# A decoder block's attention: heads innermost in the stored query scores, stores issued by ScalarE, and loads moved ahead

### What does this kernel compute?

```python
rk = (e @ Wrk + brk).reshape(WIN, nh, hd)
rq = (e @ Wrq + brq).reshape(WIN, nh, hd)
c2c = jnp.einsum('bqhd,bkhd->bhqk', q, k)
qps = jnp.einsum('bnhd,whd->bhnw', q, rk)
c2p = qps[:, :, qi[:, None], relpos]
kps = jnp.einsum('bnhd,whd->bhwn', k, rq)
p2c = kps[:, :, relpos, qi[None, :]]
logits = (c2c + c2p + p2c) / math.sqrt(hd * scale_factor)
...
x = _layernorm(x + _L0_attn_ref(x, ...), axis=-1)
x = _layernorm(x + _L0_xattn_ref(x, ctx_1024, ...), axis=-1)
x = _layernorm(x + _L0_ffn_ref(x, ...), axis=-1)
```

### Which lines change?

Five things change.

1. The scratch and the tiles of the query scores are laid out as [row, position, head] in place of [row, head pair, position, head of the pair]. A row's positions of eight heads are one run in DRAM and in SBUF. ScalarE's copy writes pairs of neighbouring heads, and VectorE's addition reads every eighth element.
2. The two stores of the query scores are issued by ScalarE, after its copy; SyncE keeps the store of the key scores and all loads.
3. The residual input, Wo and its bias are loaded in the attention block, ahead of the slot weights, into tiles on the far side of SBUF.
4. w_down and the second group of context rows are loaded in the join in place of the rounds. The rounds quantise w_down first, then w_gate and w_up.
5. In the rounds ScalarE squares the context rows at the same place in each round.

```diff
-        c_scr = nc.dram_tensor("c2p_scratch", [RING, S, HH // 2, (S + TAIL) * 2], F32, kind="Internal").ap()
+        c_scr = nc.dram_tensor("c2p_scratch", [RING, S, S + TAIL, HH], F32, kind="Internal").ap()
-        c2p = sb("c2p", [S, RING, HH // 2, S, 2])
+        c2p = sb("c2p", [S, RING, S, HH])
...
-                sp.dma_start(c_scr[i, :, :, 2 * S:], c2p[:, i, :, 0:TAIL].rearrange("s h j r -> s h (j r)")).then_inc(s_scr, 16)
+                sp.dma_start(c_scr[i, :, S:], c2p[:, i, 0:TAIL]).then_inc(s_scr, 16)
...
-    PITCH = HP * (S + TAIL) * 2
+    PITCH = (S + TAIL) * HH
-        st_c = sb("c2p_staged", [S, STAGES, HP, 2 * S])
+        st_c = sb("c2p_staged", [S, STAGES, S, HH])
...
-                i, d = v % STAGES, v % RING
-                sp.wait_ge(s_ce, v + 1)
-                after(sp, s_in[d], 96 * (v // RING))
-                sp.dma_start(c_scr[d, 0:CUT, :, 2 * (S - CUT):2 * S], st_c[0:CUT, i, :, 2 * (S - CUT):]).then_inc(s_st[i], 16)
-                sp.dma_start(c_scr[d, CUT:S, :, 0:2 * S], st_c[CUT:S, i]).then_inc(s_st[i], 16)
+                i = v % STAGES
                 sp.wait_ge(s_pe, v + 1)
                 sp.dma_start(p_scr[v], st_p[:, i].rearrange("s h n -> s (h n)")).then_inc(s_st[i], 16)
...
-                first = 2 * (S - 1)
-                sp.dma_start(c2p[0:CUT, d, :, 0:CUT].rearrange("s h j r -> s h (j r)"),
-                             skewed(c, first, PITCH - 2, CUT, [[2 * (S + TAIL), HP], [1, 2 * CUT]])).then_inc(s_in[d], 16)
-                sp.dma_start(c2p[CUT:S, d].rearrange("s h j r -> s h (j r)"),
-                             skewed(c, first + CUT * (PITCH - 2), PITCH - 2, S - CUT,
-                                    [[2 * (S + TAIL), HP], [1, 2 * S]])).then_inc(s_in[d], 16)
+                first, step = HH * (S - 1), PITCH - HH
+                sp.dma_start(c2p[0:CUT, d, 0:CUT].rearrange("s j h -> s (j h)"),
+                             skewed(c, first, step, CUT, [[1, CUT * HH]])).then_inc(s_in[d], 16)
+                sp.dma_start(c2p[CUT:S, d].rearrange("s j h -> s (j h)"),
+                             skewed(c, first + CUT * step, step, S - CUT, [[1, S * HH]])).then_inc(s_in[d], 16)
...
+            sp.dma_start(x_in[:, :], a["x"].rearrange("b s d -> (b s) d").rearrange("(t p) d -> p t d", p=P)).then_inc(s_early, 16)
+            sp.dma_start(wo[:, :, :], a["Wo"].rearrange("(k p) n -> p k n", p=P)).then_inc(s_early, 16)
+            sp.dma_start(bo[:, :], row(a["bo"], P)).then_inc(s_early, 16)
             sp.wait_ge(s_pm, NU)
             for name, t in early.items():
                 sp.dma_start(t, a[name].rearrange("(k p) n -> p k n", p=P)).then_inc(s_early, 16)
-            sp.wait_ge(s_early, 16 * len(early))
+            sp.wait_ge(s_early, 16 * (3 + len(early)))
...
+            act.wait_ge(s_scr, 16 * (B // 2 + RING))
...
-                act.copy(st_c[:, v % STAGES], rel_ps[0:S, :, 0:2 * S]).then_inc(s_ce, 1)
+                act.copy(st_c[:, v % STAGES].rearrange("s e (p r) -> s p e r", r=2),
+                         rel_ps[0:S, :, 0:2 * S].rearrange("s p (e r) -> s p e r", r=2)).then_inc(s_ce, 1)
+
+            def store_c2p(v):
+                if not unit(v):
+                    return
+                i, d = v % STAGES, v % RING
+                act.wait_ge(s_ce, v + 1)
+                after(act, s_in[d], 96 * (v // RING))
+                act.dma_start(c_scr[d, 0:CUT, S - CUT:S], st_c[0:CUT, i, S - CUT:]).then_inc(s_st[i], 16)
+                act.dma_start(c_scr[d, CUT:S, 0:S], st_c[CUT:S, i]).then_inc(s_st[i], 16)
...
                 evac_c2p(t + LEAD)
                 evac(t, 1)
+                store_c2p(t + LEAD)
                 expo(t + 1, 1)
...
-                dve.tensor_tensor(t.rearrange("s (h r) j -> s h r j", r=2),
-                                  log_ps[0:S, q, 0:QUAD].rearrange("s (h r j) -> s h r j", h=2, r=2),
-                                  c2p[:, d, 2 * q:2 * q + 2].rearrange("s h j r -> s h r j"), ALU.add).then_inc(s_add, 1)
+                dve.tensor_tensor(t, log_ps[0:S, q, 0:QUAD].rearrange("s (h j) -> s h j", h=4),
+                                  c2p[:, d, :, quad(q)].rearrange("s j h -> s h j"), ALU.add).then_inc(s_add, 1)
... (join: the loads of bo, x_again and Wo go, and their waits)
             prep.load(sp, 0, 0)
+            sp.wait_ge(prep.s_ctx[0], 16)
+            sp.wait_ge(prep.s_one, 1)
+            prep.load(sp, 1, 1)
+            sp.dma_start(w_dn[:, :, :], a["w_down"].rearrange("(k p) i -> p k i", p=P)).then_inc(s_dn, 16)
+            sp.wait_ge(s_dn, 16)
... (rounds)
-            sp.dma_start(w_dn[:, :, :], a["w_down"].rearrange("(k p) i -> p k i", p=P)).then_inc(s_w, 16)
-
-            prep.load(sp, 1, 1)
...
-                if r:
-                    prep.square(act, rd + 3, 1 - v, r, (3 * v + r + 1) % 2, gg + 1 + v)
+                prep.square(act, rd + 3, 1 - v, r, (3 * v + r + 1) % 2, gg + 1 + v)
...
-                if c < 4:
-                    q, piece = q_gu, w_gu[:, bass.ds(WT * gg + 2 * c, 2)].rearrange("r t d -> r (t d)")
+                if c < 2:
+                    q, piece = q_dn, w_dn[:, gg, c * (I_FF // 2):(c + 1) * (I_FF // 2)]
                 else:
-                    q, piece = q_dn, w_dn[:, gg, (c - 4) * (I_FF // 2):(c - 3) * (I_FF // 2)]
-                dve.wait_ge(s_w, 3 * 16)
+                    q, piece = q_gu, w_gu[:, bass.ds(WT * gg + 2 * (c - 2), 2)].rearrange("r t d -> r (t d)")
+                    dve.wait_ge(s_w, 2 * 16)
```

More of the change, by code:

```diff
@@ L44, with decoder_kernel @@
 NEG = -1.0e30
-def decoder_kernel(nc, a, out, debug=None):
+def decoder_kernel(nc, a, out):
     with ExitStack() as ctx:
@@ L63, in decoder_kernel @@
         x_tok = tok[:, 0:NT * D].rearrange("p (t d) -> p t d", t=NT)
[L64 to L69, removed]
+        with ExitStack() as far:
+            x_in = far.enter_context(nc.sbuf_tensor("x_again", [P, NT, D], F32, side="right"))
+            wo = far.enter_context(nc.sbuf_tensor("wo", [P, KT, D], F32, side="right"))
+            bo = far.enter_context(nc.sbuf_tensor("bo_row", [P, D], F32, side="right"))
+            project_and_attend(nc, a, ident, qk_T, early, x_in, wo, bo, o_tok)
+            x_T = ctx.enter_context(nc.sbuf_tensor("x_T1", [P, KT, T], F32))
+            inner = ctx.enter_context(ExitStack())
             w = SlotWeights(nc, inner)
             prep = Context(nc, a, inner)
-            join_and_fold(nc, a, ident, early, o_tok, x_tok, x_T, w, prep, P, NT)
+            join_and_fold(nc, a, ident, early, o_tok, x_in, wo, bo, x_tok, x_T, w, prep, w_dn, P, NT)
+        with inner:
             rounds(nc, a, ident, x_T, w, prep, w_gu, w_dn)
@@ L174, in row @@
     return v.rearrange("(o n) -> o n", o=1).broadcast_to([parts, v.shape[0]])
[L177 to L182, removed]
 NU = 2 * B
@@ L189, with project_and_attend @@
 CUT = 64
-def project_and_attend(nc, a, ident, qk_T, early, o_tok):
+def project_and_attend(nc, a, ident, qk_T, early, x_in, wo, bo, o_tok):
     with ExitStack() as ctx:
@@ L213, in project_and_attend @@
         project(nc, a, ident, qk_T, v_tok, tab_c, tab_p, c2p, lhs, rhs, q_scr, c_scr, s_scr)
-        attend(nc, a, ident, early, qk_T, v_tok, tab_c, tab_p, c2p, lhs, rhs, q_scr, c_scr, p_scr, s_scr, o_tok)
+        attend(nc, a, ident, early, x_in, wo, bo, qk_T, v_tok, tab_c, tab_p, c2p, lhs, rhs, q_scr, c_scr, p_scr, s_scr, o_tok)
 def project(nc, a, ident, qk_T, v_tok, tab_c, tab_p, c2p, lhs, rhs, q_scr, c_scr, s_scr):
@@ L325, in _ @@
                                base=HD - 1, pattern=[[HD, HH]], channel_multiplier=-1).then_inc(s_made, 1)
-            pool.memset(c2p[:, :, :, :, :], NEG).then_inc(s_made, 1)
+            pool.memset(c2p[:, :, :, :], NEG).then_inc(s_made, 1)
             pool.wait_ge(s_rel, 5)
@@ L463, in _, with attend @@
             steps(dve, NP, pairs)
-def attend(nc, a, ident, early, qk_T, v_tok, tab_c, tab_p, c2p, lhs, rhs, q_scr, c_scr, p_scr, s_scr, o_tok):
+def attend(nc, a, ident, early, x_in, wo, bo, qk_T, v_tok, tab_c, tab_p, c2p, lhs, rhs, q_scr, c_scr, p_scr, s_scr, o_tok):
     HP = HH // 2
@@ L507, in attend @@
         s_o = sem("inverse_sums_then_o_ready")
-        s_early = sem("early_weights_in")
+        s_early = sem("join_inputs_in")
         block = ctx.enter_context(nc.Block())
@@ L789, in turned, with join_and_fold @@
                      banks[:, i, 0:KT * 2 * MP].rearrange("p (k m) -> p k m", k=KT)).then_inc(self.s_cte, 1)
-def join_and_fold(nc, a, ident, early, o_tok, x_tok, x_T, w, prep, TP, NT):
+def join_and_fold(nc, a, ident, early, o_tok, x_in, wo, bo, x_tok, x_T, w, prep, w_dn, TP, NT):
     NG = 6
     AHEAD = 5
-    PARTS = (0, 2, 8, NT)
     with ExitStack() as ctx:
@@ L805, in sem @@
             return ctx.enter_context(nc.semaphore(name))
-        wo = sb("wo", [P, KT, D])
-        bo = sb("bo_row", [TP, D])
         wq, wk, wih, whh = (early[n] for n in ("xWq", "xWk", "xgru_wih", "xgru_whh"))
@@ L818, in join_and_fold @@
```

(12 more changed lines are left out.)

### What does the profiler show before the change?

One profiled execution on the slowest core, in us unless ns is written; L12 is line 12 of the kernel. 1 busy time (PEld: TensorE's weight loads), 2 busy tenths in 40 slices (PEclk: granted clock), 3 DMA queues, 4 the chain that ended last, 5 costly groups with the idle time before them and its releaser, 6 DMA issues. The chain is left out here.

```text
span 893.6 us, 14402 instructions
## 1 busy us (share of the span) xinstructions
PE 784.6 (88%) x4916; PEld 670.6 (75%) x4916; DVE 546.3 (61%) x1222; ACT 451.2 (50%) x1127; POOL 268.2 (30%) x285
## 2 busy tenths in 40 slices
PE   4896899899999677799999999999999994589996
PEld 3783778687778565679898888878988893478884
DVE  3234566576564174376677566666757667579983
ACT  1202444354343244365765674576667563567774
POOL 5100223232232156031212121122213112367774
PEclk9996799899797698899999999999999997899999
DMA  5237888888886412400020002000100000000000
GB/s 162 91 123 203 216 229 218 220 228 224 215 220 177 149 39 44 123 1 1 2 69 1 1 1 72 1 1 1 63 8 1 1 1 0 1 1 19 19 18 30
DMA packets 86710, 71.37 MB, mean 80 GB/s; under 512 B 27183, under 2 KB 80747, under 8 KB 86635
## 3 DMA queue, kind: packets, MB, share of 16 engines
q1 hardware_dynamic: 84699, 69.24, 28.9%
q10 hardware_dynamic: 1936, 1.17, 0.5%
HBM read 41.43 MB, written 28.97 MB: 79 GB/s over the span
## 5 line engine op out<-in xcount | busy, mean ns | idle before, releaser
L664 POOL TENSOR_TENSOR soft<-soft,neg_top 112x448 f32<-112x448 f32 x64 | 59.6, 932 | 200.2 <-DVE neg_top L687 200.2
L595 PE MATMUL log_ps<-rhs,lhs 128*112 128x112 f32 x512 | 71.7, 290 | 11.8 <-DMA lhs<-p2c_scratch 11.6
L1225 POOL TENSOR_TENSOR h_tail<-x_T,h_head 128x448 fp32r<-128x448 f32 x24 | 36.3, 1530 | 145.5 <-DVE x_T L1402 105.3
L635 ACT COPY prob_T<-pt_ps 112x448 f32<-112x448 f32 x64 | 34.2, 534 | 89.5 <-PE pt_ps L605 89.5
L595 PEld LDWEIGHTS log_ps<-rhs,lhs 128*112 128x112 f32 x512 | 64.2, 202 | 16.9 <-DMA lhs<-p2c_scratch 15.4
L683 DVE TENSOR_TENSOR soft<-log_ps,c2p 112x448 f32<-112x448 f32 x64 | 39.8, 623 | 43.0 <-PE log_ps L595 42.8
L615 PEld LDWEIGHTS o_ps<-v_tok,prob_T 112*112 112x112 f32 x512 | 59.2, 195 | 8.3 <-ACT prob_T L635 8.3
L615 PE MATMUL o_ps<-v_tok,prob_T 112*112 112x17 f32 x512 | 61.4, 263 | 4.2 <-ACT prob_T L635 1.2
L673 DVE COPY p2c_staged<-rel_ps 112x896 f32<-112x896 f32 x32 | 34.9, 1091 | 45.4 <-PE rel_ps L575 45.4
L649 ACT COPY c2p_staged<-rel_ps 112x896 f32<-112x896 f32 x32 | 29.0, 905 | 55.1 <-PE rel_ps L575 55.1
L769 POOL TENSOR_SCALAR ctx_rstd<-ctx_ssq 125x4 f32<-125x4 f32 x15 | 2.9, 193 | 144.5 <-ACT ctx_squares L763 144.2
(11 more groups left out here) (259 smaller groups left out, 2174.7 us busy)
## 6 DMA issues: line engine op xcount, KB each, us to landing
p2c_scratch<-p2c_staged SPq DMA_DIRECT2D x32, 392.0 KB, 4.7
ctx_rows<-in_ctx_dram SPq DMA_DIRECT2D x5, 1500.0 KB
lhs<-p2c_scratch SPq DMA_DIRECT2D x32, 224.0 KB, 3.3
c2p_scratch<-c2p_staged SPq DMA_DIRECT2D x32, 168.0 KB, 3.5
c2p<-c2p_scratch SPq DMA_DIRECT2D x32, 168.0 KB, 4.0
c2p_scratch<-c2p_staged SPq DMA_DIRECT2D x32, 128.0 KB, 2.9
c2p<-c2p_scratch SPq DMA_DIRECT2D x32, 128.0 KB, 4.0
q_scratch<-qk_T SPq DMA_DIRECT2D x8, 448.0 KB, 2.9
```

The costliest lines, as they stand in the source:

```text
L595: mm = pe.matmul(log_ps[0:S, q, i * S:(i + 1) * S], lhs[:, d, 4 * q + i], rhs[:, d, 4 * q + i], start=True, stop=True)
L664: pool.tensor_tensor(t, t, neg_top[:, v % 3, quad(q)].unsqueeze(2).broadcast_to([S, 4, S]), ALU.add).then_inc(s_sub, 1)
L1225: pool.tensor_tensor(h_tail[:, k], h[:, k], h_head[:, k], ALU.subtract).then_inc(s_ht, 1)
```

### How long did it take before?

| | before |
|---|---|
| time, median of three runs (lowest to highest) | 899.87 us (895.39 to 905.75) |
| the profiled execution: its time, its span | 895.3 us, 893.6 us |
| busy over the span: TensorE, VectorE, ScalarE, GpSimd | 88%, 61%, 50%, 30% |
| mean granted TensorE clock | 0.933 |
| DMA packets; under 512 B; under 2 KB | 86710; 27183; 80747 |
| moved by DMA | 71.37 MB |
| the last instruction of attention starts | 296.09 us |

### Did it help?

New time over old: 0.957, so faster.

The changed kernel takes 863.81 us (median of four runs, 859.38 to 865.44) against 902.81 us before in the same comparison, a ratio of 0.957 (95% interval 0.949 to 0.965).

What follows compares the result with a forecast made beforehand. It took TensorE and the DMA engines as nearly level limits of attention, with TensorE the only limit after the change. Gains 12 + 8 + 9 + 2 = 31 us took 899.9 to 869 us, range 852 to 886.

Steps and rivals of the forecast that it cites:

- fewer runs cut the DMA share by about a fifth: Attention: query-score store and load fall from 896 runs to 224 a unit, cutting DMA share a fifth; TensorE alone limits.
- I take 12 us for its waits: Attention: TensorE's waits, mostly for operands that come by DMA (11.6 us), go away; gain 12 us.
- 8 us for the clock: Attention: TensorE's granted clock rises from 0.90 towards 1.00; the full step is worth some 17 us, 8 taken.
- ScalarE gets two issues of about 0.45 us a unit: Attention: ScalarE's work is 3.1 us of a 6.5 us unit, so the added issues fit and cost nothing.
- The rival: Attention: 32-byte steps double VectorE's 0.62 us additions, softmax chain sets a unit at 7.3 us: 915 us; slower 0.04.
- Loading w_down in the join: 9 us: Start of the slot rounds: VectorE's 12.0 us wait for w_down before the first query product goes; gain 9 us.
- the join's own wait: 2 us: Join: the 7.0 us wait for Wo runs beside transposes that must be done anyway, so gain only 2 us.

### Why was the prediction right in its time and wrong in its reason?

The prediction was 869 us with a range of 852 to 886; the time was 863.8 us.

**The main cause** of the 39 us is SyncE's queue in attention. It issued nine DMAs a unit with hardly a gap, for 92 of the 100 us from 150 to 250 us, and TensorE waited 6.5 us of them for operands (lhs) that this queue loads. With the two stores of the query scores moved to ScalarE, the loads moved and the old layout kept, the kernel took 856.7 us, and 886.1 us without the move of the stores: 29.4 us. The smaller part is the moved loads and squares: alone they took the kernel from 901.9 to 886.1 us. The new layout, as it was added, gave nothing: with it the time is 863.8 us, 7.2 us more than with the old one.

**The step that failed: fewer runs cut the DMA share by about a fifth, and so TensorE becomes the only limit.** The prediction took a DMA share of 0.88 for a limit. With all the old runs and the two stores on ScalarE, the DMA engines reached 0.92 and 250 GB/s, in place of 0.89 and 225 with all issues on SyncE, and TensorE's waits for lhs were gone. The share fell far less than a fifth: at the same 250 GB/s it was 0.92 with 896 runs of the query scores a unit and 0.88 with 224 (and the reordering left out of ScalarE's copy), and the two kernels took 856.7 and 857.6 us. The fifth itself is not worked out in the prediction; by its own counts 672 of 2,160 runs go, nearly a third. TensorE did become the limit (busy for 97.5 of 100 us), but by the other half of the change. That half, the time that SyncE gets back, stands in the sum with nothing: the prediction counted the moved stores only as a cost for ScalarE. So the time came out right by luck, since the change carried both at once. With the fewer runs and all issues on SyncE, the kernel took 877.0 us, by the medians 9.1 us less than with the old runs, and the times of the two overlap. The hint was in the timeline of before, a queue in which every issue starts where the last one ends. It is no proof: with two other issues moved to ScalarE (the loads of queries and keys), SyncE's timeline was as full, 93.1 of 100 us, and the kernel took 860.0 us. Whether the queue is short of issue time or of something else stays open.

**"I take 12 us for its waits" and 8 us for the clock.** The sum was near: attention ended 22.6 us earlier in the profiled executions. The waits for lhs are gone, and from 80 to 260 us the clock was 0.94 where it had been 0.90 from 80 to 270, nearly the half of the step to 1.00 that the 8 us stood for. The 12 us were a little more than all the listed waits for lhs of that stretch, 10.9 us. With the old layout and the stores on ScalarE it was 1.00 (150 to 250 us), and attention ended 5.3 us earlier still.

**"ScalarE gets two issues of about 0.45 us a unit; that fits and costs nothing on the path."** This held: with those issues and the old layout TensorE stood still for no more than 0.14 to 0.15 us a unit from 150 to 250 us, a gap that it had before too. What cost was not in the sum: ScalarE's reordering copy grew from 0.91 to 0.98 us just ahead of the copy of the probabilities, TensorE's gap grew to 0.21 us a unit, and its clock fell at times. With the reordering alone left out of the copy, the clock from 150 to 250 us was 1.00 and the time 857.6 us.

**The rival: reading 32 bytes apart doubles the additions, and the softmax chain sets a unit.** The addition did grow, from 0.62 to 0.96 us, but VectorE had room: with an addition that reads neighbours and everything else as changed, the time was 863.3 us, the same.

**"Loading w_down in the join: 9 us; the join's own wait: 2 us."** The start of the rounds became 5.9 us shorter, not 9, because the scale of the state, which comes from ScalarE, then ended last. The join gained 0.0 us: its first output product starts 7.6 us after the end of attention with the wait for Wo and without it; TensorE's transposes and ScalarE's copies of them fill that time. Two gains were missing from the sum. TensorE no longer ran at a mean clock of 0.72 in the first round (2.9 us, from 11.3 and 8.4 us), and the earlier squares of the context go with a gain of 1.1 us in the first round of each group, four times; the last round gave 0.65 us back. Together 5.9 + 2.9 + 4.4 - 0.6 = 12.6 us, as in the table of the stages; alone, loads and squares gave 15.8 us by the medians.

### What carries over to other kernels?

Look at the issuing engine's own timeline before calling the DMA engines the limit. A queue whose issues touch one another for a whole stage can be the limit even where the DMA share reads 0.9, and handing two issues of nine to an engine with room was worth 29 us here; but a full timeline does not prove it, so move an issue and measure. A layout that makes DMA runs longer gave nothing once that queue had room (857.6 against 856.7 us), and it costs where an engine on the path must do the reordering. An instruction that grows by half but sits on an engine with room was free here; one that grew by 8% just ahead of what TensorE waits for was not.

### What was not expected of the hardware?

- In the kernels with the stores on ScalarE, the granted clock stayed at 1.00 from 150 to 250 us where TensorE stood still for 0.14 to 0.15 us a unit (busy 97.7 us of 100, the query scores' layout old or new), and fell to 0.50 for some 3 us about every 24 us where it stood still for 0.19 to 0.22 us a unit, waiting for ScalarE (busy 97.4 to 97.5 us). Those 0.06 us a unit went with some 6 us of time, most of it through the clock: a unit with such a fall took 6.8 to 7.1 us, one without it 5.7 us.
- One and the same issue of SyncE, the larger load of the query scores, took 0.67 to 1.55 us on average in these kernels (150 to 250 us), and was longest where SyncE issued for over 88 of 100 us.
- The addition went from 623 to 963 ns when the step between its elements in SBUF went from 8 to 32 bytes, and with neighbouring elements it took 621 ns; the copy of 896 elements, which then writes pairs 32 bytes apart, went only from 905 to 978 ns.
